# A prelude with unread products and moved weight products, two later transposes, and 88 raw columns instead of 96

### Which function is being tuned?

```python
x = x + attn_a(layernorm(x))   # 16 heads of 8; the softmax runs over features: z = softmax(q^T k / sqrt(8)), per head 8 x 8
x = x + ffn(layernorm(x))      # 2 experts: sum_k top_k_values[k] * relu(h (wi + B_k A_k)^T) wo^T
x = x + attn_b(layernorm(x))   # 8 heads of 32, low-rank K and V
x = x + ffn(layernorm(x))      # the same weights again
# attn_b: q = h Wq^T; kv = h Wd^T; k = kv Wk^T; v = kv Wv^T; softmax(q k^T / sqrt(32)) v; then Wo^T
```

### What does the change do?

Four edits. `WARM` = 25 products of the identity matrix, written to bank 0, which the next product there overwrites, are issued on TensorE as soon as the identity is there. The effective weights are formed one expert at a time, the second behind the `mix` products; the key and value weights come behind the first transposes of the second layer norm, in the bank of the feed-forward result, and ScalarE and VectorE take them in the new order. The last chunk's transposes stand at steps 119 and 121 instead of 117 and 118. `RAW` is 88 instead of 96.

```diff
@@ -115,7 +115,8 @@
         HB = ((4, 6), (1, 6))
         YB, TR, LB, QB = 0, 1, 2, 3
         OUTB, TURN4 = (6, 7, 6, 4), (6, 7, 4, 4)
-        WKV = 2
+        WKV = YB
+        WARM = 25
         MIXB, TURN2 = (4, 5, 2, 3), (TR, TR, QB, QB)
 
         s_in = [sem(f"s_in{b}") for b in range(NB)]
@@ -249,7 +250,7 @@
 
 
 
-        RAW = 96
+        RAW = 88
         GP = BK - RAW
 
 
@@ -277,7 +278,7 @@
             return RING[(scores_before(u) + u) % NE]
 
 
-        OUT_STEPS, TURN_STEPS = (STEPS - 16, STEPS - 15, STEPS - 3), (STEPS - 11, STEPS - 10)
+        OUT_STEPS, TURN_STEPS = (STEPS - 16, STEPS - 15, STEPS - 3), (STEPS - 9, STEPS - 7)
 
         def hidden_bank(i):
             return HB[i // ITEMS][i % 2]
@@ -481,20 +482,24 @@
             act.wait_ge(s_am, 1)
             act.activation(ze, zs, ACT.Exp, bias=zmin, scale=-1.0, accum_out=zsum).then_inc(s_ze, 1)
             act.preload_act_table(ACT.Sqrt)
-            for e in range(E2):
+
+            def effective(e):
                 act.wait_ge(s_weffp, e + 1)
                 act.copy(wh[:, e, :], ps[:, 6 + e, :]).then_inc(s_wh, 1)
+
+            effective(0)
+
+
+            root(1, 1, 0, 1)
+            normalise(1, 0, 1, range(2, TB))
+            effective(1)
+            high_half(1, 0, TR)
+            root(1, 2, 1, 2)
+            act.wait_ge(s_sign, 1)
+            relus(0)
+            normalise(1, 1, 2)
             act.wait_ge(s_wkvp, 1)
             act.copy(wkv, ps[:, WKV, :]).then_inc(s_wkv, 1)
-
-
-            root(1, 1, 0, 1)
-            normalise(1, 0, 1, range(2, TB))
-            high_half(1, 0, TR)
-            root(1, 2, 1, 2)
-            normalise(1, 1, 2)
-            act.wait_ge(s_sign, 1)
-            relus(0)
             relus(1)
 
             def take_hT(b):
@@ -706,15 +711,19 @@
             for n, (dst, bank) in enumerate(((ntm, 1), (mix, 0))):
                 dve.wait_ge(s_ap, n + 4)
                 dve.tensor_copy(dst, ps[:, bank, 0:D]).then_inc(s_az, 1)
-            for e in range(E2):
+
+            def effective_low(e):
                 dve.wait_ge(s_wh, e + 1)
                 dve.tensor_tensor(wl[:, e, :], ps[:, 6 + e, :], wh[:, e, :], ALU.subtract).then_inc(s_wl, 1)
+
+            effective_low(0)
 
 
             add_first(0)
             ln(1, 0, 1)
             normalise(1, range(2), 1)
             add_first(1)
+            effective_low(1)
             low_half(1, 0, TR)
             ln(1, 1, 2)
             dve.wait_ge(s_sign, 1)
@@ -884,6 +893,11 @@
                 last.then_inc(s_tr[k], 1)
 
 
+            pe.wait_ge(s_const, 1)
+            for _ in range(WARM):
+                mm(ps[:, 0, 0:P], ident[:, :], ident[:, :], start=True, stop=True)
+
+
             pe.wait_ge(s_const, 4)
             for b in range(NB):
                 if b == 2:
@@ -902,26 +916,23 @@
             mm(ps[:, 0, 0:D], t1, awq, start=True, stop=True).then_inc(s_ap, 1)
             pe.wait_ge(s_wi, 16)
             pe.wait_ge(s_hT0, NB)
-            for e in range(E2):
+
+            def effective(e):
                 pe.wait_ge(s_pick, e + 1)
                 mm(ps[:, 6 + e, :], la, lbx[:, e, :], start=True, stop=False)
                 mm(ps[:, 6 + e, :], ident[:, :], wi, start=False, stop=True).then_inc(s_weffp, 1)
 
-            pe.wait_ge(s_wb, 16 * 5)
-            for n, w in enumerate((bwk, bwv)):
-                last = mm(ps[:, WKV, n * H * HD:(n + 1) * H * HD], bwd, w, start=True, stop=True)
-            last.then_inc(s_wkvp, 1)
+            effective(0)
             pe.wait_ge(s_az, 3)
             mm(ps[:, 1, 0:D], zn, awv, start=True, stop=True).then_inc(s_ap, 1)
             pe.wait_ge(s_az, 4)
             mm(ps[:, 0, 0:D], ntm, awo, start=True, stop=True).then_inc(s_ap, 1)
             pe.wait_ge(s_az, 5)
             for b in range(NB):
-                if MIXB[b] == WKV:
-                    pe.wait_ge(s_wkv, 1)
                 for t in range(TB):
                     last = mm(ps[:, MIXB[b], t * P:(t + 1) * P], hT(b)[:, t * P:(t + 1) * P], mix, start=True, stop=True)
                 last.then_inc(s_mixp, 1)
+            effective(1)
 
 
             def hidden(i):
@@ -943,6 +954,8 @@
             def down(i):
                 ft = i % FT
                 pe.wait_ge(s_r, i + 1)
+                if i == 0:
+                    pe.wait_ge(s_wkv, 1)
                 if ft == 0 and i:
                     pe.wait_ge(s_xf, i // FT)
                 for t in range(TB):
@@ -978,9 +991,14 @@
                 pe.wait_ge(s_hT2, b) if b else pe.wait_ge(s_hl, 2)
                 transposes(2, b, TR)
 
-            pe.wait_ge(s_wl, E2)
             pe.wait_ge(s_x1, 1)
             turn_second(0)
+
+            pe.wait_ge(s_wb, 16 * 5)
+            for n, w in enumerate((bwk, bwv)):
+                last = mm(ps[:, WKV, n * H * HD:(n + 1) * H * HD], bwd, w, start=True, stop=True)
+            last.then_inc(s_wkvp, 1)
+            pe.wait_ge(s_wl, E2)
             pe.wait_ge(s_x1, 2)
             hidden(0)
             hidden(1)
```

### Where does the old version spend its time?

The page is one execution under the profiler, slowest core; times in us unless marked ns, Lnnn a source line. Parts: engine busy times, 40 slices in busy tenths (PEclk is TensorE's granted clock), DMA queues, the critical chain, the costliest instruction groups (busy, mean ns, idle before and its releaser), DMA issues.

```text
span 571.1 us, 16104 instructions
## 1 busy us (share of the span) xinstructions
PE 524.2 (92%) x6776; PEld 269.5 (47%) x6776; DVE 432.2 (76%) x782; ACT 365.6 (64%) x700; POOL 387.6 (68%) x197
## 2 busy tenths in 40 slices
PE   3878966898999999999999999999999999799887
PEld 3645642244354554455455445445545535234565
DVE  5347447898988888887888878888888863888653
ACT  5454531255876777776777777777677777497353
POOL 4103252294799999999999999999999997600110
PEclk9979996799999999999999999999999999799999
DMA  6000031165000004002200400400130040030011
GB/s 186 2 0 2 9 75 29 28 170 135 2 4 2 3 3 21 6 3 9 16 4 3 23 3 3 22 4 3 8 18 4 2 22 3 4 18 1 2 38 37
DMA packets 20778, 13.23 MB, mean 23 GB/s; under 512 B 9986, under 2 KB 18434, under 8 KB 20706
## 3 DMA queue, kind: packets, MB, share of 16 engines
q1 hardware_dynamic: 17810, 8.53, 11.8%
q0 software_dynamic: 1504, 2.82, 1.9%
q10 hardware_dynamic: 1392, 0.85, 0.5%
HBM read 2.59 MB, written 1.05 MB: 6 GB/s over the span
## 4 chain that ended last, share of the span: by engine, by line
PE 64%; DVE 11%; POOL 8%; SPq 5%; ACT 5%; issue 3%; DMA 3%; ACTq 0%; DVEq 0%; POOLq 0%
PE ps L1014 28%; PE ps L1102 15%; DVE mpart L766 6%; PE ps L939 5%; PE ps L1119 4%; PE ps L1123 3%; SPq L194 3%; PE ps L949 3%; POOL bsum L427 3%; ACT prob L543 2%; POOL wide L385 2%; PE ps L883 1%; SPq L321 1%; PE ps L955 1%; POOL bsum L423 1%
## 5 line engine op out<-in xcount | busy, mean ns | idle before, releaser
L766 DVE TENSOR_REDUCE mpart<-ps 128x1 f32<-128x512 f32 (+1 forms) x474 | 315.1, 726 | 58.7 <-PE ps L1014 40.8
L543 ACT ACTIVATE prob<-ps 128x512 f32<-128x512 f32 x512 | 266.9, 610 | 58.7 <-PE ps L1014 57.7
L427 POOL TENSOR_TENSOR bsum<-bsum,prob 128x1664 f32<-128x1664 f32 x56 | 209.5, 3742 | 8.0
L1014 PE MATMUL ps<-Qs,Ks 98*32 98x512 f16 x2048 | 179.8, 380 | 2.1 <-DMA Qs<-ml 1.8
L1014 PE MATMUL ps<-Ks,Qs 96*32 96x512 f16 x1744 | 159.1, 380 | 0.7
L1102 PE MATMUL ps<-prob,V 128*32 128x512 f32 x1024 | 135.1, 596 | 0.3 <-ACT prob L543 0.3
L423 POOL TENSOR_TENSOR bsum<-prob 128x1664 f32<-128x1664 f32 x28 | 104.8, 3744 | 15.7 <-ACT prob L543 15.7
L385 POOL TENSOR_SCALAR wide<-x,rstd,shift 128x128 f32<-128x128 f32 x40 | 25.2, 642 | 103.9 <-DVE shift L641 103.9
L1014 PEld LDWEIGHTS ps<-Qs,Ks 98*32 98x32 f16 x2048 | 61.2, 96 | 66.5 <-ACT prob L543 35.0
L1014 PEld LDWEIGHTS ps<-Ks,Qs 96*32 96x32 f16 x1744 | 51.6, 95 | 71.4 <-DVE mpart L766 30.6
L1102 PEld LDWEIGHTS ps<-prob,V 128*32 128x32 f32 x1024 | 34.2, 111 | 24.7 <-issue 3.1
(11 more groups left out here) (117 smaller groups left out, 376.8 us busy)
## 6 DMA issues: line engine op xcount, KB each, us to landing
rcol<-osum SPq DMA_DIRECT2D x112, 2.0 KB, 1.8
orec<-orow SPq DMA_DIRECT2D x28, 64.0 KB, 5.9
x<-x_in SPq DMA_DIRECT2D x4, 256.0 KB, 4.9
Ks<-prob SPq DMA_DIRECT2D x32, 32.0 KB, 1.9
out<-x SPq DMA_DIRECT2D x4, 256.0 KB, 2.3
Ks<-prob SPq DMA_DIRECT2D x6, 128.0 KB, 2.7
Ks<-prob POOLq DMA_DIRECT2D x6, 128.0 KB, 3.9
Qs<-prob SPq DMA_DIRECT2D x6, 128.0 KB, 2.8
```

What stands on the lines that cost most here:

```text
L427: gp.tensor_tensor(total, total, gp_part(prob[:, s0 + n, :]), ALU.add).then_inc(s_add, 1)
L543: act.activation(prob[:, step % NP, j * BK:(j + 1) * BK], ps[:, ring_of_score(e), :], ACT.Exp, scale=SCALE).then_inc(s_p, 1)
L766: dve.reduce_max(mpart[:, col, j:j + 1], src, axis=AX).then_inc(s_maxed, 1)
L1014: last = mm(ps[j * HD:(j + 1) * HD, bank, :], rows[:, j * HD:(j + 1) * HD], columns, start=True, stop=True)
```

### What were the times without the change?

| what | value |
|---|---|
| median of 3 runs | 570.76 us |
| profiled execution | 572.86 us, span 571.1 us |
| TensorE, VectorE, ScalarE, GpSimd busy | 524.2, 432.2, 365.6, 387.6 us |
| raw products of the totals (L1123), 200 to 400 us | 512 records, 13.6 us busy |
| products of the added part (L1119), 200 to 400 us | 128 records, 14.2 us busy |
| GpSimd's first add of a quad (L423), idle before it, 200 to 400 us | 2.5 us over 17 |
| one chunk in the chain of waits (values at 385.59, then at 433.62 us) | 48.03 us |
| the identity matrix complete | 1.46 us |
| first token block landed | 4.05 us |

### What was predicted before the run?

A serial path bounds the prelude, TensorE the main loop, and waits for GpSimd delay the last chunk's transposes. Gains 5.0 + 3.5 + 1.0 = 9.5 us, taken as 9, gave 561.8 us, range 558.5 to 566.

### What happened to the run time?

Faster: a run takes 1.3% less time than it did.

The changed kernel takes 563.47 us, the median of 4 runs (562.9 to 565.78), beside 571.21 us (4 runs, 569.8 to 572.49) for the kernel before. The ratio is 0.9873, 95% interval 0.9836 to 0.991, which is 571.21 x 0.0127 = 7.3 us less. The profiled execution of the changed kernel is the longest of its four, 565.78 us with a span of 564.0 us; that of before took 572.86 us, span 571.1 us. The two spans differ by 7.1 us.

A forecast was written before the change was run, and what follows sets the result against it.

The forecast's parts named there:

- Full pace from the first transposes on: Prelude: 25 unread products bring TensorE to full pace by 9.6 us, so later blocks wait only for normalising; brings 1.3 us.
- The product behind the weights: Prelude: the scaled matrix's product starts at 23.92 us though ready at 21.2; with one weight product left ahead, some 2.7 us go.
- The half pace of the hidden products: Prelude: moved products fill two TensorE gaps of 1.5 us before 33.11 us; hidden products at full pace give another 1.5 us.
- The prelude's sum of 5.0 us: Prelude: three gains give 5.5 us, less perhaps 0.5 us of new waiting for ScalarE, which copies the key weights later.
- The wait in the last chunk: Last chunk: the 4.09 us wait before the transpose should nearly vanish behind two steps of about 2 us; 3.5 us.
- The raw columns: Main loop: fewer raw columns save TensorE 1.4 us over 28 totals; with GpSimd's longer adds, 1.0 us of gain counted.
- the rival in which GpSimd becomes the limit: GpSimd limits (84 adds, 5.7 us), half-pace unread products delay the prelude 2.6 us, other gains fail: 575 us; slower put at 0.03.

### Why was the prediction right, and which step of it missed?

**The time and the main cause.** Forecast were 561.8 us and some 9 us less; measured were 563.47 us and 7.3 us less. The main cause, by the traces, is that the serial prelude ends earlier: the main loop starts 3.3 us sooner, at 143.94 us instead of 147.24. In the prelude the moved weight products weigh most: with the unread products, 88 raw columns and the later transposes in, but the weight products in their old places, the kernel took 566.7 us, and its main loop started at 145.49 us (141.66 to 142.41 in three more executions that have both the moved and the unread products). The second part is the last chunk, 2.1 us, where a wait of 4.09 us became one of 2.71 us; with the transposes back in their old steps alone the kernel took 566.12 us. By the times of these two kernels the two edits are not told apart. The loop gave 1.7 us, of which the raw columns explain 1.2.

**Full pace from the first transposes on: right.** It was said that the unread products would bring the engine to full pace by 9.6 us and give 1.3 us. Their 50 records took 7.98 us from 1.52 us on, so to 9.50 us, and the first groups of eight product records behind the first transposes took 1.06 us instead of 1.91. (It was said of these rows that they are the transposes; they are the products of the token tiles with themselves, and the transposes of the same blocks quickened with them.) The copy behind these products came 0.9 us earlier than before the change (16.80 and 17.73 us). Without the unread products the first hidden product came at 30.80 us, with them at 29.40 to 29.82 us in four executions: 1.0 to 1.4 us.

**The product behind the weights: right.** It was said that the scaled matrix's product waits 2.7 us behind weight products nobody needs yet. From that copy to this product it took 6.19 us before and takes 3.52 us now: 2.67 us less.

**The half pace of the hidden products: right, on its own.** It was said that the moved products fill TensorE's two gaps of 1.5 us before the first hidden product and that the hidden products then run at full pace, for another 1.5 us. One gap is gone and 0.71 us of the other is left. The granted clock in 30 to 40 us is 1.00 now, and 0.61 to 0.71 with the old order. From the first hidden product to that of the fourth hidden item it takes 36.09 - 29.82 = 6.27 us, against 40.04 - 31.88 = 8.16 us with the old order: 1.9 us, with a new wait of 0.54 us for ScalarE's copy of the key weights, which had been put at 0.5, already taken off.

**The prelude's sum of 5.0 us: 3.3 us in the profile.** A hidden item is the group of hidden products for 128 hidden features and one block of tokens. At the fourth item the changed kernel is 41.14 - 36.09 = 5.0 us ahead, as counted. That the sum fits so well is in part luck: 4.0 us had been counted up to the first hidden product and 1.0 behind it, and it became 3.3 and 1.8 (8.03 us from the first hidden product to the fourth item's before, 6.27 after). At the main loop it is 3.3 us ahead. The rest was lost between the first feed-forward layer and the loop. The chain of waits of the changed kernel there (start, duration, engine, line):

```profile
81.06 1.01 PE ps L1044 x2
...
106.98 1.64 PE ps L968 x2
...
109.95 0.59 ACT prob L534
```

The chain of the kernel that differs from it only by the last chunk's transposes, back in their old steps:

```profile
80.86 0.61 PE ps L1044 x2
...
105.19 1.19 PE ps L968 x2
...
107.71 0.58 ACT prob L534
```

The chain before the change:

```profile
86.11 0.59 PE ps L1026 x2
...
113.30 0.58 ACT prob L529
```

From the first row to the last the changed kernel takes 109.95 - 81.06 = 28.89 us, the other execution 26.85 us, on the same instructions; before the change the same stretch took 113.30 - 86.11 = 27.19 us. The first pair of products takes 1.01 us in one and 0.61 in the other, the later pair 1.64 and 1.19: the mean granted clock of the stretch is nearly the same, 0.64 and 0.62, but in the changed kernel's profile more of the products on which the chain hangs fall on the lower clock level. Two more executions with the same prelude took 27.25 and 27.88 us. So the 1.7 us lost here (28.89 - 27.19) belong to this execution and not to the change; the four executions with this prelude spread over 2.3 us at the main loop. That the clock of this stage takes part in the time was not foreseen.

**The wait in the last chunk: the step that failed.** "The wait of 4.09 us before the last chunk's transpose should nearly vanish" was right of that wait, and 3.5 us was too high a price for it. (Only the first of the two transposes waited for GpSimd before the change; it was said that both do.) Between the last chunk's output projections it gave 38.92 - 36.82 = 2.1 us, and 2.7 to 3.2 us in three more executions with the same order there (36.26, 36.02 and 35.76 us; 38.92 us is the stretch from the projection of block 0 to that of block 2 before the change). By the medians of the times, with the transposes back, it is 2.7 us. TensorE, let go earlier, reached the total of the chunk's first quad before VectorE had added it up: 2.71 us of waiting, until 0.10 us after VectorE's last sum. While TensorE stood at the transpose, that sum was done in its shadow. With this total one step later the wait moved to GpSimd's tiles, 1.31 and 1.70 us, and the time stayed, 563.35 us. What limits this stretch is the work of VectorE and GpSimd between the layer norm and the transposes, and the prediction looked at TensorE and GpSimd alone.

TensorE's clock shows the same. The total and the scores behind it in the kernel with 96 raw columns put back, and in the kernel without the unread products:

```profile
488.50 1.86 PE L1137 MATMUL ps<-bsum,ones 128*32 128x512 f32 x8 [1.87 <-issue]
490.05 2.01 PE L1032 MATMUL ps<-Qs,Ks 98*32 98x512 f16 x16
```

```profile
488.29 1.06 PE L1137 MATMUL ps<-bsum,ones 128*32 128x512 f32 x8 [1.91 <-issue]
489.15 1.07 PE L1032 MATMUL ps<-Qs,Ks 98*32 98x512 f16 x16
```

Behind nearly the same wait TensorE ran at the lower clock level in one and at the higher in the other, yet the stretch from the projection of block 1 to that of block 2 took 32.20 and 31.94 us: the faster TensorE waited 1.35 us for GpSimd's tiles instead.

GpSimd also became slower there. Its normalising of one tile in the changed kernel, and with the transposes at their old steps (minimum, median, maximum in ns):

```profile
L386 POOL TENSOR_SCALAR wide<-x,rstd,shift x8: 449/2448/2584, 482.8 to 496.1; 128x128 f32<-128x128 f32 x8
```

```profile
L386 POOL TENSOR_SCALAR wide<-x,rstd,shift x8: 443/444/2472, 480.2 to 489.3; 128x128 f32<-128x128 f32 x8
```

A tile takes 0.44 us when VectorE runs no sums, and 2.45 us while VectorE's sums of 2.29 us run. With the old steps VectorE waited for the transposes after three sums, and three of the eight tiles were slow; now five sums run beside the tiles, and five are slow. The Trainium skill, page "SBUF — State Buffer", section "SBUF: two separate sides", says that VectorE, in an operation with two SBUF inputs, and GpSimd, in one that reads SBUF, hold a shared port pair in turn for a whole instruction. The trace agrees: one tile of GpSimd passes per sum of VectorE.

**The raw columns: right, with a side that was not foreseen.** 1.0 us were counted from fewer raw columns. With 96 columns put back alone the loop was 1.2 us longer, and a chunk 48.02 us instead of 47.86. Five executions with 88 columns took 327.06 to 327.47 us for the loop, the two with 96 took 328.25 and 328.76 us. GpSimd was said to have about 1 us free per chunk; the idle time before its first adds, 2.5 us between 200 and 400 us, is 0.6 us per chunk, and all of it is gone. TensorE still did not wait for it in the loop, so the rival in which GpSimd becomes the limit did not come. (That rival, with the unread products at half pace, was put at 575 us; its two costs of 5.7 and 2.6 us on 570.76 us make 579.) But GpSimd falls behind: its last add ends 7.1 to 8.5 us after the output projection of block 0 in the five executions with 88 columns, and 5.5 and 5.6 us after it in the two with 96. In the changed kernel's profile this holds up VectorE's layer norm by 0.8 us, which is in the wait of 2.71 us.

**What stays open.** Putting back one edit at a time costs 0.29% (order), 0.43% (transposes), 0.13% (raw columns) and 0.13% (unread products) by the ratios, together 0.98 of the 1.27%. Each ratio has an interval of some 0.2 to 0.37% to either side, and each of the four overlaps that of the changed kernel. So the size of each part is taken from the traces, of which there is one per kernel, and not from the times. Of the loop's 1.7 us some 0.5 are not explained. How much of the unread products' microsecond reaches the end is not settled.

### What carries over to other kernels?

When an engine's wait is taken away, ask which of the next instructions in its order was finished in the shadow of that wait, and whose work it is. Products that are only needed later are best placed in an idle gap of TensorE: they leave the critical path, and where the clock had fallen after the gap they also keep it up. A single profile of a stage in which the clock changes carries that stage's luck, here 2.3 us; compare marks over several executions before a loss is explained.

### What did the runs show of the hardware?

- After TensorE gaps of 1.50 and 1.49 us with 0.63 us of work between them the hidden products ran at the lower of the two clock levels, 1.06 us per pair, and at the higher, 0.59 us per pair, when the gaps were filled but for 0.71 us.
- Between 80 and 110 us, where TensorE works in short pieces with waits between, the clock changes level several times, and at other moments in each execution: from 80 to 85 and from 85 to 90 us the granted clock was 0.55 and 0.80 in the changed kernel's profile, 0.68 and 0.50 in the one with the transposes at their old steps. The same stretch of the chain took 28.89, 26.85 and, before the change, 27.19 us.
- An operation of VectorE on 128 x 8 elements, which takes 0.17 us elsewhere, took 0.97 us at 478.54 us and ended at 479.51 us; GpSimd's last add ended at 471.73 + 7.74 = 479.47 us. In the kernel without the unread products, where GpSimd's add ended at 477.48 us, ahead of the layer norm, VectorE's operation was not delayed, and the total waited 1.91 us instead of 2.71. In two more executions, where GpSimd's last add also ran into it, the operation took 0.66 and 0.40 us and ended 0.03 us after that add.
